# Attention and mixture of experts on one core: first batch prepared alone, zero fills in two parts, maximum's rows on ScalarE's queue, biases added by VectorE

## Chip, cores and metric

One core of a Trainium2 chip runs the whole program, one launch. The metric is the device time of one execution in microseconds (us). The engines are TensorE (PE in the profile, with PEld for its weight loads), VectorE (DVE), ScalarE (ACT), GpSimd (POOL) and SyncE (SP, here only an issuer of DMAs). They run in program order each and meet at semaphores.

## What is computed

Eight batches of 128 channels by 256 tokens. Each goes through a gated cross attention with 16 heads of 8 dimensions, then through a router that picks 8 of 64 experts per row, 64 small gated experts and a shared one.

```python
# per batch b: target = layernorm(x[b]), source = ctx[b], mask[b] (256), SIZE = 128, HEADS = 16, HEAD_DIM = 8
q = Wq @ target + bq ;  k = Wk @ source + bk ;  v = Wv @ source + bv      # 128 x 256 each
dot  = (q_h^T k_h) / sqrt(8) with masked entries at -1e6                 # 16 heads, 256 x 256
x1   = x + tanh(g_xattn) * concat_h(softmax(dot) @ v_h)
h    = layernorm(x1) ;  scores = sigmoid(h @ gate_w.T)                   # 64 experts
top 8 of the best 4 of 8 groups, weights normalised and times 2.5
out  = x1 + tanh(g_ffn) * (sum_k w_k * expert_k(h) + shared(h))
```

## The kernel before, in words

The attention runs over the batches b = 0 to 7 in *periods*. The work of a batch goes down a line of stages:

- `inputs(b)` (POOL) normalises x into `xn` and masks the context into `srcm`; it needs the row statistics `mv1`, `rsq` of DVE and POOL. `project(b)` (PE) makes q and k into the PSUM tile `qkp` and v into `vps` (both in tile `pj`), with eight matmuls: four real ones and four with one contracted row, which add the biases out of `bias`.
- q and k are split into three bf16 parts: `first_part` (ACT), `first_rest` (DVE), `second_part` (ACT), `last_part` (POOL), into `parts`. `stage_values` (ACT) copies v to `Vz` (aliased on tile `W`).
- `stack(b)` (SP) writes `parts` to `parts_d` in HBM by one DMA of 384 KB, waits for it, and reads it back by 14 DMAs into the stacked operands `Qst`, `Kst` (aliased on tile `YG`): twelve of parts and two of mask rows (`mrows_d`). `stack(b)` begins only when all of `stack(b-1)` has landed (semaphore `stacked`).
- `scores(b, n)`, n = 0 to 15 (PE, L949) gives scores into `ps`; `maxima` (DVE, L705) takes the row maxima `mx`. After n = 15, `split_max` (DVE), `transpose_max` (PE) and `max_rows` (ACT, L552) turn the maxima into 48 rows `mt`, and `stack_max(b)` (SP, L304) puts them into three more rows of `Qst` by three DMAs of 8 KB.
- `scores_t(b, n)` (PE, L970) gives the transposed scores with the maximum already taken off, `probs` (ACT, L567) the exponentials `PT`, `attend` (PE, L984) the product with v in `pav`, `out_tokens` (L994), `normalise_out` and `residual` the result, and then come the row norm, the router, the slots of the chosen experts, and the scatter of the rows to `tok_rows` in HBM (POOL, L445).

Period b holds `scores_t(b)`, `scores(b+1)`, `project(b+3)` and the router of b-1 side by side; so the fetch runs `AHEAD` = 4 batches deep. Nothing but the written order sets who comes first on an engine. SP's order before the periods is `stack(0)`, `stack(1)`, `stack(2)`, `stack_max(0)`, the shared expert's weights `shw`; in a period `stack(b+3)`, then `stack_max(b+1)`. PE's order at a period's start is `out_tokens(b-1)`, `scores(b+1, 0)`, `scores(b+1, 1)`, `project(b+3)`, then `scores_t(b, 0)`.

`tok_rows` has to be filled with zeros first: `fill_rows` (POOL, L375) sends 512 KB per DMA, 19 of them in one go before period 0 and two more in each later period. `take_index(b)` waits for its share of them.

After the periods come the shared expert and 92 tiles of 128 rows, each with its expert's weights (lines 1107 to 1129 on PE). The change does not touch that part.

Of the kernel before, what the change touches and what calls it, by code (L numbers as in the profile page):

```python
# [6 lines left out]
HEADS, HD = 16, 8  # L7
# [33 lines left out]
FILL_FIRST = 16 * ((E + NBUF + FILL_ROWS) // NBUF)  # L41
FILL_SIGNAL = 16 * (FILL_ROWS // NBUF)
# [32 lines left out]
def build(nc, x, ctx_in, mask, gx, gf, cst, wsm, bv, eb, wexp, wdown, wshared, out):  # L75
# [8 lines left out]
    with ctx:  # L84
# [12 lines left out]
        bias = sb("bias", [1, 3, C])  # L97
# [3 lines left out]
        ones = sb("ones", [P, P])  # L101
# [16 lines left out]
        mk = sb("mk", [1, T])  # L118
# [118 lines left out]
        names = """const_in x_in src_in mask_in pool_ready dve_order ve1_ready rs1_ready tanh_ready bias_ready xn_ready p0_ready r1_ready p1_ready  # L237
# [20 lines left out]
        def _(sp):  # L258
            for dst, s in ((cs[:, :], cst), (ws[:, :], wsm), (bias[:, :, :], bv),
# [3 lines left out]
            sp.dma_start(ysh[:, :, :].rearrange("p b t -> p (b t)"),  # L263
                         mask.rearrange("b t -> (b t)").unsqueeze(0).broadcast_to([P, B * T])).then_inc(S["mask_in"], 16)
            sp.dma_start(xall[:, :, :], x.rearrange("b c t -> c b t")).then_inc(S["x_in"], 16)
            sp.dma_start(x1all[:, :, :], ctx_in.rearrange("b c t -> c b t")).then_inc(S["src_in"], 16)
# [31 lines left out]
            def stack_max(b):  # L298

                sp.wait_ge(S["mt_ready"], b + 1)  # L300
                sp.nop(nofuse=True)
                for i in range(PARTS):
                    row = Qst[ROWS + i:ROWS + i + 1, b % AHEAD, :, :]
                    sp.dma_start(row, mt[i * HEADS:(i + 1) * HEADS, :]).then_inc(S["max_stacked"], 16)  # L304

# [53 lines left out]
        def _(pool):  # L359
            nc.gpsimd.memset(zeros[:, :], 0.0).then_inc(S["pool_ready"], 1)  # L360
            nc.gpsimd.memset(powc[:, :], -0.5).then_inc(S["pool_ready"], 1)
            pool.wait_ge(S["pool_ready"], 2)
            pool.wait_ge(S["ve1_ready"], 1)
            nc.gpsimd.tensor_tensor(rs1[:, :], ve1[:, :], powc[:, :], ALU.pow).then_inc(S["rs1_ready"], 1)
# [83 lines left out]
            for b in range(AHEAD - 1):  # L448
                inputs(b)
                last_part(b)  # L450
# [754 lines left out]
```

## Time and profile before

| | us |
|---|---|
| Median of 3 runs | 757.08 (756.99 to 760.37) |
| The profiled execution | 756.91 |
| its span in the trace | 754.6 |
| first `scores_t(0)` on PE | 115.93 |
| last scatter landed, first expert rows fetched | 423.35 |
| mean TensorE clock granted | 0.838 of full |

The page that the profiler makes of one execution lists busy time by engine, the span in 40 slices, the DMA queues, the chain of work that ended last, the costliest groups of instructions, and the DMA issues. The trace behind it can be asked for the instructions in order of time (the timeline), for the chain in order of time, and for busy time by stretch. Each timeline row gives start, length, engine, source line, operation, tiles, count, and in brackets how long the engine idled before it and what released it. "SPq" is a DMA issued on SP's queue, and its length is the issue, not the transfer.

### The profile page before, as it was taken

The numbers are of one execution on the slowest core, as the hardware profiler recorded it, in microseconds if no ns is written. First come the engines' busy times: TensorE is split into PE (matmuls) and PEld (weight loads), VectorE is DVE, ScalarE is ACT, GpSimd is POOL, SyncE is SP. The second block draws the span as 40 slices with busy tenths as digits, with TensorE's granted clock in tenths as the row PEclk, the third lists the DMA queues.
The fourth block names the chain that finished last, engine by engine and source line by source line (L and its number), as shares of the span: only waits on it lengthen the run. The fifth ranks groups of instructions, "written<-read, shape, count | busy, mean of one in ns | idle before, by whom it ended". The sixth has DMA issues, their size and how long they took to land.

```text
span 754.6 us, 9956 instructions
## 1 busy us (share of the span) xinstructions
PE 521.3 (69%) x2442; PEld 300.5 (40%) x2442; DVE 304.7 (40%) x846; ACT 172.4 (23%) x396; POOL 330.8 (44%) x518
## 2 busy tenths in 40 slices
PE   0348408578786874796859878878788877777850
PEld 0223204334343432343324645545555544454530
DVE  7305105375647464557344133333332332323324
ACT  0010004243323242333411222222211211121210
POOL 0234201034838372766876400000317577847574
PEclk9999999776556555655559999999999999999995
DMA  5045982442533343221121587787889889979892
GB/s 194 2 83 123 385 235 58 56 119 47 113 89 92 102 102 92 79 78 64 58 110 48 174 252 245 244 262 238 269 265 275 275 269 281 280 251 283 265 282 71
DMA packets 74220, 128.42 MB, mean 170 GB/s; under 512 B 10505, under 2 KB 43530, under 8 KB 72786
## 3 DMA queue, kind: packets, MB, share of 16 engines
q1 hardware_dynamic: 62722, 92.97, 43.9%
q0 software_dynamic: 11184, 34.88, 13.2%
q8 instruction: 12, 0.20, 0.1%
q10 hardware_dynamic: 288, 0.26, 0.1%
q14 instruction: 14, 0.11, 0.1%
HBM read 86.42 MB, written 41.45 MB: 169 GB/s over the span
## 4 chain that ended last, share of the span: by engine, by line
DMA 34%; PE 20%; SPq 17%; DVE 11%; issue 9%; POOL 6%; ACT 2%; POOLq 0%; DVEq 0%
DMA XR<-tok_rows 17%; DMA YG<-mt 8%; PE pav L984 4%; DVE mx L705 4%; PE pt L1129 3%; DMA YG<-mrows_d 3%; SPq L326 3%; SPq L325 3%; PE ps L949 3%; DMA parts_d<-parts 3%; PE pt L970 3%; POOL tok_rows L445 2%; SPq L333 2%; SPq L338 2%; SPq L291 2%
## 5 line engine op out<-in xcount | busy, mean ns | idle before, releaser
L705 DVE TENSOR_REDUCE mx<-ps 128x2 f32<-128x512 f32 x128 | 85.8, 687 | 110.6 <-PE ps L949 108.7
L1114 PE MATMUL ps<-W,XT 128*128 128x352 f32 x356 | 122.2, 466 | 0.3 <-ACT XT L603 0.3
L567 ACT ACTIVATE PT<-pt 128x512 f32<-128x512 f32 x128 | 75.1, 596 | 145.9 <-PE pt L970 145.1
L970 PE MATMUL pt<-YG 79*128 79x256 bf16 x256 | 73.0, 393 | 48.7 <-DMA YG<-mt 47.7
L949 PE MATMUL ps<-YG 76*128 76x256 bf16 x256 | 73.8, 395 | 27.9 <-DVE mx L705 25.0
L1129 PE MATMUL pt<-W,INTT 88*128 88x256 f32 x352 | 91.2, 381 | 0.0
L884 DVE COPY YR<-pt 128x256 f32<-128x256 f32 x88 | 37.4, 425 | 120.9 <-PE pt L1129 120.9
L1107 PE MATMUL pj<-cs,XR 128*128 128x128 f32 x180 | 39.6, 303 | 63.3 <-DMA XR<-tok_rows 62.9
L508 POOL TENSOR_TENSOR poolpad<-powc 128x1 f32<-128x1 f32 x32 | 5.9, 198 | 163.2 <-DMA tok_rows<-YR 163.0
L445 POOL DMA_INDIRECT tok_rows<-h,idx x64 | 63.8, 997 | 18.4 <-issue 16.1
L511 POOL DMA_INDIRECT YG<-tok_rows,idxall x64 | 61.6, 963 | 19.3 <-issue 17.1
L1114 PEld LDWEIGHTS ps<-W,XT 128*128 128x128 f32 x356 | 61.3, 192 | 19.8 <-issue 1.2
L874 DVE TENSOR_TENSOR INT<-SIL,ps 128x176 f32<-128x176 f32 x89 | 30.1, 338 | 94.2 <-ACT SIL L608 94.2
L608 ACT ACTIVATE SIL<-ps 128x176 f32<-128x176 f32 x89 | 28.3, 318 | 170.5 <-PE ps L1114 170.5
L1107 PEld LDWEIGHTS pj<-cs,XR 128*128 128x128 f32 x180 | 18.5, 142 | 112.2 <-DMA XR<-tok_rows 109.4
L1129 PEld LDWEIGHTS pt<-W,INTT 88*128 88x128 f32 x352 | 60.3, 192 | 4.9
L970 PEld LDWEIGHTS pt<-YG 79*128 79x128 bf16 x256 | 30.6, 134 | 78.1 <-DMA YG<-mt 50.4
L984 PE MATMUL pav<-PT,W 128*32 128x256 f32 x512 | 54.1, 563 | 0.7 <-ACT PT L567 0.6
L949 PEld LDWEIGHTS ps<-YG 76*128 76x128 bf16 x256 | 29.3, 130 | 56.0 <-DVE mx L705 44.2
L603 ACT ACTIVATE XT<-pj 128x256 f32<-128x256 f32 x90 | 34.6, 384 | 73.1 <-PE pj L1107 72.5
L394 POOL TENSOR_TENSOR parts<-qkr,parts 128x512 bf16<-128x512 f32 x8 | 9.2, 1154 | 79.2 <-ACT parts L539 79.2
L878 DVE COPY INTT<-pav 88x256 f32<-88x256 f32 x88 | 36.3, 412 | 3.2 <-PE pav L1121 0.5
(176 smaller groups left out, 627.5 us busy)
## 6 DMA issues: line engine op xcount, KB each, us to landing
W<-wexp_dram SPq DMA_DIRECT2D x92, 352.0 KB, 3.4
W<-wdown_dram SPq DMA_DIRECT2D x92, 192.0 KB, 4.2
tok_rows<-zeros POOLq DMA_DIRECT2D x33, 512.0 KB, 10.5
XR<-tok_rows SPq DMA_DIRECT2D x92, 128.0 KB, 3.9
tok_rows<-YR SPq DMA_DIRECT2D x88, 128.0 KB, 3.7
YG<-parts_d SPq DMA_DIRECT2D x72, 64.0 KB
YG<-parts_d SPq DMA_DIRECT2D x24, 192.0 KB
parts_d<-parts SPq DMA_DIRECT2D x8, 384.0 KB, 2.8
```

The costliest lines, as they stand in the source:

```text
L445: pool.indirect_dma_start(tok_rows, bass.IndirectOffsetOnAxis(idx[:, k:k + 1], 0), h[:, b % 2, :], None).then_inc(S["scattered"], 16)
L511: pool.indirect_dma_start(YG[:, b, k, :], None, tok_rows, bass.IndirectOffsetOnAxis(idxall[:, b, k:k + 1], 0)).then_inc(yg_last[k] if b == ...
L567: nc.scalar.activation(PT[:, hp % QUAD, s, :, :], pt[:, n % 2, :].rearrange("p (h t) -> p h t", h=2), ACT.Exp).then_inc(S["probs_ready"], 1)
L705: v.tensor_reduce(mx[:, tt, 2 * u:2 * u + 2], ps[:, n % 2, :].rearrange("p (h s) -> p h s", h=2), AX.X, ALU.max).then_inc(S["s_used"], 1)
L878: v.tensor_copy(INTT[:, n % 2, :, :], pav[0:IH, 0:2 * P].rearrange("p (k c) -> p k c", k=2)).then_inc(S["it_copied"], 1)
L884: v.tensor_copy(YR[:, n, :], pt[:, n % 2, 0:T]).then_inc(S["y_copied"], 1)
L949: last = mm(ps[:, n % 2, a * T:(a + 1) * T], Qst[0:ROWS, b % AHEAD, 2 * u + a, tt * P:(tt + 1) * P], Kst[0:ROWS, b % AHEAD, 2 * u + a, :], ...
L970: last = mm(pt[:, n % 2, a * T:(a + 1) * T], Kst[:, b % AHEAD, head, s * P:(s + 1) * P], Qst[:, b % AHEAD, head, :], start=True, stop=True)
L984: last = mm(pav[j * CT:(j + 1) * CT, half * T:(half + 1) * T], Vz[:, b % AHEAD, s, head_of(hp, a), :], PT[:, hp % QUAD, s, a, :], start=(s ...
L1107: last = tr(pj[:, n % 2, k * P:(k + 1) * P], XR[:, n % NBUF, k * P:(k + 1) * P], ident)
L1114: last = mm(ps[:, n % 2, 0:2 * I], XT[:, n % 2, k, :], W[:, n % NBUF, k * 2 * I:(k + 1) * 2 * I], start=(k == 0), stop=(k == KF - 1))
L1129: last = mm(pt[:, n % 2, 0:T], INTT[:, n % 2, k, :], W[0:IH, n, KF * 2 * I + k * T:KF * 2 * I + (k + 1) * T], start=(k == 0), stop=(k == 1))
```

## The change

1. **First batch alone.** The DMAs of x, context and mask of batch 0 come first on SP's queue, ahead of the constants; the other seven batches follow in three DMAs. DVE takes the statistics of batch 0 first and POOL its `rsq`, `xn`, `srcm`. Most of DVE's memsets move behind `first_rest(0)` into `set_up`. The memset of 15 rows by 8192 of the stack's tile (`YG`) goes from DVE to POOL's start; the one of `zeros` moves behind the three first `last_part`.
2. **Fills spread.** Of the first 21 fills, ten go out in period 0 and eleven in period 1, both after `inputs`; from period 2 on it is two a period as before.
3. **Maximum's rows on ACT's queue.** `stack_max` goes away; ACT issues the three DMAs itself behind its copy to `mt`.
4. **Biases by DVE.** The one-row matmuls, `mk`, `ones` and `stage_values` go away. `add_biases` (DVE) makes `qk` in SBUF out of `qkp` with two instructions of 128x256 and `Vz` out of `vps` with four of 128x64.
5. **Order in a period.** PE does `scores(b+1, 0)` and `(b+1, 1)` ahead of `out_tokens(b-1)`. DVE does `take_slots(b-2)` ahead of `normalise_out(b-1)`, then `add_biases(b+3)`.

SP's queue ahead of the periods, before (stack 2, its mask rows, the maximum's rows of batch 0, the shared weights, stack 3):

```order
L276 DMA parts_d<-parts 128x6x256
L291 DMA YG<-parts_d 8x4096 x3
L292 DMA YG<-parts_d 24x4096
L291 DMA YG<-parts_d 8x4096 x3
L292 DMA YG<-parts_d 24x4096
L291 DMA YG<-parts_d 8x4096 x3
L292 DMA YG<-parts_d 24x4096
L295 DMA YG<-mrows_d 4x16x256 x2
L304 DMA YG<-mt 1x16x256 x3
L314 DMA shw<-wshared_dram 128x2176
L276 DMA parts_d<-parts 128x6x256
```

After, the row `YG<-mt` is missing from this piece and from every later one on SP. ACT's queue of the changed kernel, from the last batch split ahead of the periods to the start of period 1:

```order
L525 ACTIVATE parts<-qk 128x2x256
L529 ACTIVATE parts<-qkr 128x2x256
L542 ACTIVATE mt<-pj 48x256
L546 DMA YG<-mt 1x16x256 x3
L525 ACTIVATE parts<-qk 128x2x256
L561 ACTIVATE PT<-pt 128x512 x7
L529 ACTIVATE parts<-qkr 128x2x256
L561 ACTIVATE PT<-pt 128x512 x9
L542 ACTIVATE mt<-pj 48x256
L546 DMA YG<-mt 1x16x256 x3
L581 ACTIVATE avs<-pav 128x512
```

The three `YG<-mt` left SP's queue, where they stood behind a whole stack, and stand on ACT between the copy to `mt` and the copy to `avs`.

PE at the end of period 0 and the start of period 1, before (`L957` transpose_max, `L984` attend, `L994` out_tokens, `L949` scores, `L929`, `L930`, `L937`, `L938` project):

```order
L957 MATMUL pj<-idb,mparts 48x128 x2
L984 MATMUL pav<-PT,W 32x256 x8
L994 MATMUL pav<-cs,avs 128x128 x4
L949 MATMUL ps<-YG 128x256 x4
L929 MATMUL pj<-xn,ws 128x256
L930 MATMUL pj<-ones,bias 128x256
L929 MATMUL pj<-srcm,ws 128x256
L930 MATMUL pj<-mk,bias 128x256
L937 MATMUL pj<-ws,srcm 128x128
L938 MATMUL pj<-bias,mk 128x128
L937 MATMUL pj<-ws,srcm 128x128
L938 MATMUL pj<-bias,mk 128x128
```

Then `scores_t(1, 0)` follows. The same place after:

```order
L974 MATMUL pj<-idb,mparts 48x128 x2
L1001 MATMUL pav<-PT,W 32x256 x8
L966 MATMUL ps<-YG 128x256 x4
L1011 MATMUL pav<-cs,avs 128x128 x4
L948 MATMUL pj<-xn,ws 128x256
L949 MATMUL pj<-srcm,ws 128x256
L955 MATMUL pj<-ws,srcm 128x128 x2
L987 MATMUL pt<-YG 128x256 x2
```

The four one-row matmuls are gone and the scores went ahead of `out_tokens`.

DVE's start, before:

```order
L657 MEMSET YG 15x8192
L658 MEMSET W 128x4096
L661 MEMSET W 128x8x2x8 x8
L662 MEMSET oneb 128x128
L664 CAST upb<-cs 128x128
L665 CAST idb<-cs 128x128
L666 TENSOR_SCALAR bias<-bias 1x128
L668 TENSOR_SCALAR mrows<-ysh,cs 8x2048
L673 BN_STATS st<-xall 128x6
L674 BN_AGGR mv<-st 128x2
```

All eight pairs of statistics stand together there, behind the memsets. DVE's start after, with `first_in` ahead of the first row and `x_in` behind the last:

```order
L651 BN_STATS st<-xall 128x6
L652 BN_AGGR mv<-st 128x2
L656 TENSOR_SCALAR ve<-mv 128x1
L645 MEMSET W 128x1024
L647 MEMSET W 128x8x2x8 x2
L659 TENSOR_SCALAR bcol<-ws 128x1
L661 TENSOR_SCALAR mrows<-ysh,cs 8x2048
```

The large memset of `YG` is gone, a quarter of `W` is cleared, and seven more pairs of statistics, the second `ve` and then `add_biases(0)` follow these rows.

The diff, cut to its core:

```diff
+FILL_HALF = 10 * NBUF
...
+            for dst, s in ((xall[:, 0, :], x[0, :, :]), (x1all[:, 0, :], ctx_in[0, :, :]),
+                           (ysh[:, 0, :], mask[0:1, :].broadcast_to([P, T]))):
+                sp.dma_start(dst, s).then_inc(S["first_in"], 16)
...
-            stack_max(0)
             sp.dma_start(shw[:, :], wshared).then_inc(S["shw_in"], 16)
             for b in range(B):
                 if b + AHEAD - 1 < B:
                     stack(b + AHEAD - 1)
-                if b + 1 < B:
-                    stack_max(b + 1)
...
+            nc.gpsimd.memset(shared_sb[64:MAX_ROWS, n_stack // 2:n_stack], MINUS_PAIR).then_inc(S["ones_ready"], 1)
+            pool.wait_ge(S["ones_ready"], 1)
...
+            row_scales(0, 1, 0)
+            inputs(0)
+            row_scales(1, B, 1)
             for b in range(AHEAD - 1):
-                inputs(b)
+                inputs(b + 1)
                 last_part(b)
-            inputs(AHEAD - 1)
-            pool.wait_ge(S["stacked"], STACK)
-            fill_rows(0, E + NBUF)
-            fill_rows(E + NBUF, FILL_ROWS)
...
-                if b:
+                if b == 0:
+                    fill_rows(0, FILL_HALF)
+                elif b == 1:
+                    fill_rows(FILL_HALF, E + NBUF + 2 * FILL_ROWS - FILL_HALF)
+                else:
                     fill_rows(b * FILL_ROWS + E + NBUF, FILL_ROWS)
...
                 nc.scalar.activation(mt[:, :], mtp, ACT.Copy).then_inc(S["mt_ready"], 1)
+                act.wait_ge(S["mt_ready"], b + 1)
+                for i in range(PARTS):
+                    row = Qst[ROWS + i:ROWS + i + 1, b % AHEAD, :, :]
+                    act.dma_start(row, mt[i * HEADS:(i + 1) * HEADS, :]).then_inc(S["max_stacked"], 16)
...
+            def add_biases(b):
+                dve.wait_ge(S["qk_proj"], b + 1)
+                if b:
+                    dve.wait_ge(S["r1_ready"], b)
+                v.tensor_scalar(qk[:, 0, :], qkp[:, 0, :], bcol[:, :], None, ALU.add)
+                v.scalar_tensor_tensor(qk[:, 1, :], ysh[:, b, :], ws[:, W_KC:W_KC + 1], qkp[:, 1, :], ALU.mult, ALU.add)\
+                    .then_inc(S["qk_ready"], 1)
+                dve.wait_ge(S["v_proj"], b + 1)
...
                     maxima(b + 1, 0, 2)
+                if b >= 2:
+                    take_slots(b - 2)
                 if prev:
                     normalise_out(b - 1)
+                if new:
+                    add_biases(b + AHEAD - 1)
                 if nxt:
-                    maxima(b + 1, 2, 3)
-                if b >= 2:
-                    take_slots(b - 2)
-                if nxt:
-                    maxima(b + 1, 3, 4)
+                    maxima(b + 1, 2, 4)
...
             for b in range(AHEAD - 1):
+                add_biases(b)
                 first_rest(b)
+                if b == 0:
+                    set_up()
...
-                if prev:
-                    out_tokens(b - 1)
                 if nxt:
                     scores(b + 1, 0)
                     scores(b + 1, 1)
+                if prev:
+                    out_tokens(b - 1)
```

## Rows read from the trace of the kernel before

**Rows 1.** The page: its head.
```profile
span 754.6 us, 9956 instructions
```

**Rows 2.** Timeline, start of the program: start us, length us, engine, line, operation, [idle].
```profile
0.71 0.95 POOL L360 MEMSET zeros<- 128x1024 f32 x1 [0.29 <-POOLq L1197]
...
3.83 0.43 SPq L265 DMA_DIRECT2D xall<-x_dram  x1
...
4.02 6.88 DVE L657 MEMSET YG<- 15x8192 f32 x1 [1.76 <-issue]
...
19.57 0.41 DVE L673 BATCH_NORM_STATS2 st<-xall 128x6 f32<-128x256 f32 x1
...
25.31 1.69 POOL L364 TENSOR_TENSOR rs<-ve,powc 128x8 f32<-128x8 f32 x1 [23.60 <-DVE ve L675]
...
37.75 0.60 ACT L535 ACTIVATE parts<-pj 128x512 bf16<-128x512 f32 x1
...
39.89 1.15 POOL L394 TENSOR_TENSOR parts<-qkr,parts 128x512 bf16<-128x512 f32 x1 [10.14 <-ACT parts L539]
```

**Rows 3.** The page, DMA issues: count, KB each, median us from issue to landing.
```profile
xall<-x_dram SPq DMA_DIRECT2D x1, 1024.0 KB, 9.5
```

**Rows 4.** The chain that ended last: start us, us, what (first DMA of stacks 1, 2).
```profile
60.65 2.75 DMA parts_d<-parts
...
81.30 13.07 DMA parts_d<-parts
```

**Rows 5.** Timeline, from the first scores to the first transposed scores.
```profile
64.25 1.03 PE L949 MATMUL ps<-YG 76*128 76x256 bf16 x4
...
78.47 0.38 ACT L552 ACTIVATE mt<-pj 48x256 bf16<-48x256 f32 x1 [11.79 <-PE pj L957]
...
104.75 1.89 SPq L304 DMA_DIRECT2D YG<-mt  x3
...
115.93 0.61 PE L970 MATMUL pt<-YG 79*128 79x256 bf16 x2 [26.42 <-DMA YG<-mt]
```

**Rows 6.** Timeline of POOL: the first 19 fills.
```profile
70.09 10.28 POOL L375 DMA_DIRECT2D tok_rows<-zeros  x19
```

**Rows 7.** Timeline, ends of periods 0, 2, 4, 5 (ACT) and next starts (PE).
```profile
133.70 0.38 ACT L552 ACTIVATE mt<-pj 48x256 bf16<-48x256 f32 x1 [0.50 <-PE pj L957]
...
147.16 0.61 PE L970 MATMUL pt<-YG 79*128 79x256 bf16 x2 [6.71 <-DMA YG<-mt]
...
205.05 0.38 ACT L552 ACTIVATE mt<-pj 48x256 bf16<-48x256 f32 x1 [0.57 <-PE pj L957]
...
217.98 0.61 PE L970 MATMUL pt<-YG 79*128 79x256 bf16 x2 [2.08 <-DMA YG<-mt]
...
283.08 0.38 ACT L552 ACTIVATE mt<-pj 48x256 bf16<-48x256 f32 x1 [0.45 <-PE pj L957]
...
295.65 0.61 PE L970 MATMUL pt<-YG 79*128 79x256 bf16 x2 [9.15 <-DMA YG<-mt]
...
320.75 0.38 ACT L552 ACTIVATE mt<-pj 48x256 bf16<-48x256 f32 x1 [0.45 <-PE pj L957]
...
324.32 0.61 PE L970 MATMUL pt<-YG 79*128 79x256 bf16 x2
```

**Rows 8.** Timeline of PE at the start of period 3: out_tokens, project.
```profile
206.73 1.11 PE L994 MATMUL pav<-cs,avs 128*128 128x128 f32 x4 [0.72 <-ACT avs L588]
...
208.49 1.06 PE L929 MATMUL pj<-xn,ws 128*128 128x256 f32 x2
...
212.93 0.80 PE L937 MATMUL pj<-ws,srcm 128*128 128x128 f32 x2
```

**Rows 9.** Timeline of DVE early in period 3.
```profile
219.99 0.68 DVE L785 TENSOR_TENSOR match<-slot,slots 128x512 f32<-128x512 f32 x1
...
221.19 0.47 DVE L697 SCALAR_TENSOR_TENSOR x1all<-pmi,tg,xall 128x256 f32<-128x256 f32 x1
```

**Rows 10.** Busy by stretch: PE, PEld, DVE, ACT, POOL, granted clock, DMA share, GB/s.
```profile
325.00:330.00 5.00, 4.21 (x19) 2.13 (x17) 4.83 (x14) 2.94 (x5) 2.16 (x4) 0.50 0.01 3
```

More of the change, by code:

```diff
@@ L651, in _, with clear_values, statistics @@
             step = order.step
[L652 to L662 removed]
+            def clear_values(par):
+                step(v.memset(Vz[:, par, :, :, :], 0.0))
+                for n in range(2):
+                    ins = v.memset(values_of(par, n, HD), 1.0)
+                    step(ins)
+            def statistics(b):
+                step(v.bn_stats(st1[:, :], xall[:, b, :]))
+                step(v.bn_aggr(mv1[:, b, :], st1[:, :]))
+            dve.wait_ge(S["first_in"], 48)
+            statistics(0)
+            v.tensor_scalar(ve1[:, 0:1], mv1[:, 0:1, 1], EPS, None, ALU.add).then_inc(S["ve1_ready"], 1)
+            clear_values(0)
             dve.wait_ge(S["const_in"], 16 * 6)
[L664 to L666 removed]
+            step(v.tensor_scalar(bcol[:, :], ws[:, W_QC:W_QC + 1], HD ** -0.5, None, ALU.mult))
             dve.wait_ge(S["mask_in"], 16)
@@ L670, in _, with set_up @@
             dve.wait_ge(S["x_in"], 16)
-            for b in range(B):
-                step(v.bn_stats(st1[:, :], xall[:, b, :]))
-                step(v.bn_aggr(mv1[:, b, :], st1[:, :]))
-            v.tensor_scalar(ve1[:, :], mv1[:, :, 1], EPS, None, ALU.add).then_inc(S["ve1_ready"], 1)
-            dve.wait_ge(S["tanh_ready"], 1)
+            for b in range(1, B):
+                statistics(b)
+            v.tensor_scalar(ve1[:, 1:B], mv1[:, 1:B, 1], EPS, None, ALU.add).then_inc(S["ve1_ready"], 1)
+            def set_up():
+                for par in range(1, AHEAD):
+                    clear_values(par)
+                for dst, val in ((gtop, -3.0e38), (cnt, 0.0), (lim, 0.0), (base, 0.0), (ntile, 0.0), (zer64, 0.0), (ecols, 0.0)):
+                    step(v.memset(dst[:], val))
+                step(v.memset(etab[0:1, TILES:TILES + NBUF], 0))
+                step(v.memset(oneb[:], 1.0))
+                step(v.tensor_copy(upb[:, :], cs[:, C_UP:C_UP + P]))
+                step(v.tensor_copy(idb[:, :], ident))
+                dve.wait_ge(S["tanh_ready"], 1)
             def normalise_out(b):
@@ L924, in project @@
                 if b:
-                    pe.wait_ge(S["r1_ready"], b)
-                else:
-                    pe.wait_ge(S["bias_ready"], 1)
-                for n, (rhs, w, row) in enumerate(((xn, W_Q, ones[0:1, 0:1].broadcast_to([1, T])), (srcm, W_K, mk[:, :]))):
-                    mm(qkp[:, n, :], ws[:, w:w + C], rhs[:, :], start=True, stop=False)
-                    last = mm(qkp[:, n, :], bias[:, n, :], row, start=False, stop=True)
-                last.then_inc(S["qk_proj"], 1)
+                    pe.wait_ge(S["qk_ready"], b)
+                mm(qkp[:, 0, :], ws[:, W_Q:W_Q + C], xn[:, :], start=True, stop=True)
+                mm(qkp[:, 1, :], ws[:, W_K:W_K + C], srcm[:, :], start=True, stop=True).then_inc(S["qk_proj"], 1)
                 if b:
@@ L936, in project @@
                 for s in range(2):
-                    mm(vps[:, s, :], srcm[:, s * P:(s + 1) * P], ws[:, W_V:W_V + C], start=True, stop=False)
-                    last = mm(vps[:, s, :], mk[:, s * P:(s + 1) * P], bias[:, 2, :], start=False, stop=True)
+                    last = mm(vps[:, s, :], srcm[:, s * P:(s + 1) * P], ws[:, W_V:W_V + C], start=True, stop=True)
                 last.then_inc(S["v_proj"], 1)
```

87 lines of the change are left out of this document (33 added, 54 removed).

## The prediction

> **What bounds the kernel now.** I read the chain that ended last in order of time, then the timeline around each long piece of it, then busy time by stretch. The span is 754.6 us [rows 1] and 756.91 us is the execution's own time, so 2.3 us lie outside; the median of the runs is 757.08, so the profiled execution stands for them within 0.2 us. From 423 us on the expert tiles run, which the change leaves alone. What is left is a front of 116 us and seven turns from one period to the next.
>
> In the front a line of single steps runs: batch 0 is split until 39.89 + 1.15 = 41.04 [rows 2], stack 0 takes until 60.65, stack 1 until 81.30 [rows 4]. The maximum's rows of batch 0 lie ready at 78.47 + 0.38 = 78.85, but SP issues them at 104.75, since stack 2 stands ahead of them, and TensorE starts the first transposed scores at 115.93 after 26.42 us of idleness [rows 5]. Stack 2 was slow besides: its first DMA took 13.07 us where that of stack 1 took 2.75 [rows 4], with the 19 fills of 70.09 to 80.37 [rows 6] in flight.
>
> At a turn, I count from the copy to `mt` (M) to the first transposed scores (S): 13.46, 12.93 and 12.57 us into periods 1, 3 and 5, and 3.57 into period 6 [rows 7]. Into 2 and 4, read the same way, it is 8.44 and 13.30. Into period 6 no stack is in SP's queue, so 3.57 us is what the three small DMAs need on a free queue; elsewhere they stand behind a stack's 14, or TensorE is in the long `project`.
>
> **The front, part by part.** VectorE decides when batch 0 is ready. Its `add_biases(0)` stands behind the statistics of the other seven batches, so behind the arrival of x. Before, x was issued at 3.83 [rows 2] as SP's eighth DMA and landed 9.5 us later [rows 3], at 13.3. Now three more issues of 0.43 and 0.24 MB more stand ahead of it, so I take 14.5 (13.3 to 16). Eight pairs of statistics and `ve` ran from 19.57 to 25.31, 5.74 us, about 0.7 a pair [rows 2], so seven end near 19.5. Two biases of 128x256 out of PSUM are new; the nearest row is the residual of that shape, 0.47 us [rows 9], so q and k are ready at 20.6. From there the four steps of the split took 37.75 to 41.04, 3.3 us [rows 2]; four bias instructions of a quarter of that shape, under 0.47 each and most of it beside ScalarE's first part, add 0.3. Batch 0 is split at 24.2, 16.8 us sooner.
>
> GpSimd has slack in that. `zeros` with 1024 elements a row took 0.95 us, so 8192 take 7.6 us by its rate and VectorE took 6.88 for them [rows 2]; from about 1 us it ends at 8.6. The first power took 1.69 [rows 2]; with three more steps of at most that it is through by 15.4, and with a projection of 3.7 (below) at 19.1, ahead of 20.6. `set_up` on VectorE (part of what ran between 4.02 + 6.88 = 10.90 and 19.57 before [rows 2], so under 8.7 us) delays batch 1 to about 34, but stack 1 cannot start before stack 0 has landed.
>
> Stack 0 took 60.65 - 41.04 = 19.6 us. So it lands at 43.8, stack 1 at 63.4 (a fill-free 19.6 as well; before it was 20.65), stack 2 at 83. The maximum of batch 0 is out 78.85 - 64.25 = 14.6 us after the first scores [rows 5], at 58.4, and ScalarE sends the rows at once; even with 5 us more than the 3.57 they are there by 67. What is late next is stack 1, because TensorE now has `scores(1, 0)` and `project(3)` ahead of `scores_t(0)`: 1.0 us for the scores [rows 5], then 1.06 for each of two real pairs of records and 0.80 for each of two short ones, 3.7 us [rows 8] in place of twice that. 63.4 + 4.7 = 68.1. The first transposed scores start 48 us sooner.
>
> **The turns.** ScalarE issues three DMAs ahead of `avs`. SP took 1.89 us for three [rows 5], so `out_tokens` moves from M + 1.7 [rows 7, 8] to about M + 3, with the two scores, 1.0 at most, ahead of it instead of behind. With `out_tokens` 0.9 to 1.1 and the shorter `project` 3.7, TensorE is through at about M + 7.5. VectorE in the meantime takes the slots (about 1.1 us), then the output, then the biases, which end about 1 us after S, before the third maximum is wanted; that costs nothing while TensorE needs 7.5 us, and about 1 us if it runs at double clock.
>
> When do the rows land? The lower bound is 3.57 us [rows 7], the upper the 12.6 to 13.5 of now. I take 5 to 7.5, near the lower end, because ScalarE's queue holds nothing else, and the 384 KB that took 10 us longer under fills are sixteen times these 24 KB. So the rows hide behind `project`: 7.5 into periods 1 to 4, 4.2 into 5, 3.9 into 6 (the three issues cost 0.3 there). Against 13.46, 8.44, 12.93, 13.30, 12.57 and 3.57 that saves 6.0 + 0.9 + 5.4 + 5.8 + 8.4 - 0.3 = 26.2 us.
>
> The Trainium skill speaks against this: "DMA: Bandwidth & Descriptors", section "Issuing engines are not separate DMA queues", says that DMAs of all issuers share the same 16 engines and that a second issuer saves only issue time. Its section "Queues, rings and completion order" says that each engine takes turns between the rings of different issuers, which would let small rows pass a long stack. The first alone would leave the 12.57, the second gives about 4.
>
> **The rest.** `take_slots` leaves the body of periods 2 to 6, where its 0.68 us [rows 9] lay on the chain each time: 5 x 0.7 = 3.5 us. From the last turn (into period 7) the chain is GpSimd's slots and scatters, whose start doesn't move against M: nothing. Taking `stage_values` and `mk` off ScalarE and GpSimd gives nothing either, both wait there.
>
> **Sum.** 48.0 + 26.2 + 3.5 = 77.7. 754.6 - 77.7 + 2.3 = **679 us**.
>
> **Rivals.**
>
> *Fills meet stack 3.* Ten fills go out about 12 us into period 0, behind `inputs(4)`, so near 80, and hold the engines to about 94 (half of what 19 held), just when stack 3 begins (83); its first DMA then takes 13 instead of 2.75, and the stack lands at 83 + 10.3 + 19.6 = 113, while eleven more fills start near 106. Scores of batch 3 want it at the turn into period 2, about 118. If the second fills stretch it by their own 10 us and the rows of two turns by some more, 12 us are lost: 691. For it: the 13.07 [rows 4]; against it: the 5 us of slack.
>
> *The small rows still wait for the stack.* Then the 26.2 us of the turns stay lost, not the front: 705. For it: all rows show one queue only; against it: 3.57 with a free queue. This is the Trainium skill's first rule above, which no row here shows or refutes.
>
> *The clock stays up.* TensorE is granted half its clock (1.2 of 2.4 GHz) in long stretches of the periods, as from 325 to 330 [rows 10]. Before, it idled up to 9.15 us at a turn [rows 7]. If shorter turns let the full clock last into the body, about 3.5 us of each of five bodies fall away (no more, for VectorE's 16 maxima and the router remain): 662. Against it: into period 6 there was no idle time to speak of [rows 7], and yet 325 to 330 ran at 0.50 with TensorE busy 4.21 of 5 us [rows 10].
>
> *Slower: GpSimd's memset.* The stack's tile on 15 rows is a new instruction there. It decides once it ends after about 16 us; from then on each microsecond delays everything. At 94 us, 11 ns an element against the 0.93 of `zeros`, the gain is gone; at 100 us the time would be 763. Against it: nothing in the rows is near that rate.
>
> **How the numbers follow.** Forecast 0.61 (667 to 695 with its bounds), clock 0.15, fills 0.12, rows still waiting 0.09, memset 0.02, other 0.01. The range 658 to 702 takes the forecast, the fills and most of the clock case; left out are the waiting rows, the memset and the clock case's far end, not 2 in 10. About 0.5%, 4 us, is what a measurement can tell from no change: faster 0.97, same 0.01, slower 0.02.
>
> **What would show it.** The first transposed scores near 68, right behind stack 1, with TensorE's wait ending on `YG<-mrows_d` and not on `YG<-mt`; the three small DMAs on ACT's queue; M to S near 7.5 and 4; `match` in front of the period's first transposed scores. Wrong would be: a first split later than 28, a wait for `mt` above 8 us into period 5, a wait of scores for stack 3, or a body (S to the next M) longer than the 25.1 us of period 5 [rows 7] because of the biases on VectorE.

## The result, and the profile after

| | before | after |
|---|---|---|
| median of 4 runs | 757.04 us (756.43 to 760.37) | 690.82 us (688.14 to 693.10) |
| after / before | | 0.9116, 95% interval 0.9073 to 0.9158 |
| profiled execution, its span | 756.91, 754.6 | 693.1, 690.8 |

The time fell by 66 us, 8.8%. Forecast was 679. In the profiled executions 63.8 us of span were won where 77.7 were worked out.

The page's head, to be read against [rows 1]:

```profile
span 690.8 us, 9862 instructions
```

I cut the trace at the same marks as before: S is a period's first transposed scores, M the copy to `mt` that ends it. All marks come from the timelines of PE and ACT.

| piece of the span | before | after | won | forecast |
|---|---|---|---|---|
| up to the first S | 115.93 | 68.41 | 47.5 | 48.0 |
| turns M to S into periods 1 to 6 | 13.46, 8.44, 12.93, 13.30, 12.57, 3.57 | 8.03, 7.43, 9.76, 9.87, 12.35, 3.55 | 13.3 | 26.2 |
| bodies S to M of periods 0 to 6 | 17.77, 22.91, 26.54, 25.28, 26.52, 25.10, 27.30 | 14.13, 32.84, 23.17, 25.50, 24.04, 24.51, 26.00 | 1.2 | 3.5 |
| from the last M on | 402.98 | 401.21 | 1.8 | 0 |

The front came out as worked out. Timeline of the front (start, length, engine, line, what; idle time before it and what ended it), answering to [rows 2, 5]:

```profile
24.96 1.15 POOL L388 TENSOR_TENSOR parts<-qkr,parts 128x512 bf16<-128x512 f32 x1
...
61.49 0.38 ACT L542 ACTIVATE mt<-pj 48x256 bf16<-48x256 f32 x1 [11.67 <-PE pj L974]
...
65.02 1.03 PE L966 MATMUL ps<-YG 76*128 76x256 bf16 x4 [3.57 <-DMA YG<-mrows_d]
...
68.41 0.64 PE L987 MATMUL pt<-YG 79*128 79x256 bf16 x2
```

Batch 0 is split at 26.11, the maximum's rows leave at 61.9, stack 1 has landed at 65.02, and TensorE reaches the transposed scores with no wait for the rows at all. [Rows 5] had 26.42 us of idleness there.

The turns did not come out. The end of periods 2, 4 and 5, from the timelines of SP, ACT and PE, to be read against [rows 7]:

```profile
152.27 0.76 SPq L299 DMA_DIRECT2D YG<-mrows_d  x2
...
154.01 0.38 ACT L542 ACTIVATE mt<-pj 48x256 bf16<-48x256 f32 x1 [1.19 <-PE pj L974]
154.42 2.63 ACTq L546 DMA_DIRECT2D YG<-mt  x3
...
163.77 0.61 PE L987 MATMUL pt<-YG 79*128 79x256 bf16 x2 [2.35 <-DMA YG<-mt]
...
223.50 0.83 SPq L299 DMA_DIRECT2D YG<-mrows_d  x2
...
223.59 2.92 ACTq L546 DMA_DIRECT2D YG<-mt  x3
...
235.53 0.61 PE L987 MATMUL pt<-YG 79*128 79x256 bf16 x2 [7.21 <-DMA YG<-mt]
...
260.04 0.38 ACT L542 ACTIVATE mt<-pj 48x256 bf16<-48x256 f32 x1 [0.50 <-PE pj L974]
...
263.59 0.39 PE L987 MATMUL pt<-YG 79*128 79x256 bf16 x2
```

Into period 3 the rows land 6.7 us after ScalarE's last issue, into period 5 9.0 us after it (223.59 + 2.92 to 235.53). Into period 6, with no stack under way, nothing waits for them. In all three turns from 3 to 5 transposed scores start 11.5 to 12.0 us behind the start of the stack's last issue (152.27, 187.64, 223.50 to S): about when the stack ends, it seems. The trace also keeps every DMA packet with its queue. There the rows' last packet ends at 163.2, 198.7 and 235.0, the last of the period's two fills at 164.7, 200.1 and 236.7, and the stack's last at 165.1, 200.5 and 237.2: the three transfers end within about 2 us of one another, so the times alone do not say which of them holds the rows.

The bodies hide a loss: without period 1 they gave 11.2 us, and period 1 took 9.9 of it back. Timelines of POOL, ACT and PE there, and one piece of the chain that ended last:

```profile
78.21 5.54 POOL L370 DMA_DIRECT2D tok_rows<-zeros  x10
...
99.32 0.63 ACT L525 ACTIVATE parts<-qk 128x512 bf16<-128x512 f32 x1 [12.85 <-DMA parts_d<-parts]
...
100.49 0.61 PE L987 MATMUL pt<-YG 79*128 79x256 bf16 x2 [8.47 <-ACT PT L561]
```

```profile
85.99 13.25 DMA parts_d<-parts
```

The ten fills lie in front of the write-out of batch 3's parts, which takes 13.25 us as stack 2's took 13.07 under fills [rows 4]. ScalarE may not overwrite `parts` before that, so `first_part(4)` waits 12.85 us, with all exponentials behind it, and TensorE stands 8.47 us.

What the bodies of periods 2 and 4 gained goes with TensorE's clock. Busy time by stretch (PE, PEld, DVE, ACT, POOL; then granted clock, DMA share, GB/s), bodies of periods 2 and 4, first of before, then of after:

```profile
178.51:205.05 26.54, 21.77 (x124) 11.24 (x128) 17.60 (x49) 10.71 (x20) 20.49 (x36) 0.54 0.31 76
256.56:283.08 26.52, 21.90 (x124) 11.31 (x128) 17.42 (x49) 10.72 (x21) 18.65 (x33) 0.53 0.33 84
```

```profile
130.84:154.01 23.17, 17.17 (x125) 8.85 (x127) 17.98 (x52) 10.79 (x21) 19.64 (x33) 0.72 0.58 135
199.14:223.18 24.04, 17.96 (x124) 9.29 (x128) 16.88 (x46) 10.40 (x20) 18.15 (x33) 0.72 0.29 83
```

The granted clock (0.50 is 1.2 GHz, 1.00 is 2.4; these bodies mix the two) rose from 0.54 and 0.53 to 0.72, and TensorE's busy time for as much work fell by 4.6 and 3.9 us. VectorE's hardly moved; its biases lie for the most part ahead of S, outside these stretches (in period 4 from 195.97 to 197.68).

One wait is new. From the list of waits of after (us in total, times, longest):

```profile
POOL slotp L432 <- DMA tok_rows<-zeros: 29.0, 4, 10.5
```

GpSimd waits for a period's fills at the head of the next, since VectorE hands it the slots earlier. Whether that, the fills or the stack costs the missing 14 us, the list does not tell.

### The profile page after: what moved, and what is told of

It is laid out like the page before. It is cut to its first block, busy times and chain, and to the rows that moved or that the text cites. A ratio compares the mean times of both kernels' runs of the same rounds, so it can differ in the third digit from the quotient of the medians.

```text
span 690.8 us, 9862 instructions
## 1 busy us (share of the span) xinstructions
PE 484.0 (70%) x2378; PEld 286.4 (41%) x2378; DVE 311.2 (45%) x896; ACT 168.6 (24%) x380; POOL 334.6 (48%) x513
## 3 DMA queue, kind: packets, MB, share of 16 engines
q0 software_dynamic: 11184, 34.88, 14.4%
## 4 chain that ended last, share of the span: by engine, by line
DMA 37%; SPq 18%; PE 14%; POOL 14%; issue 10%; DVE 5%; ACT 1%; ACTq 0%; POOLq 0%; DVEq 0%
DMA XR<-tok_rows 17%; DMA tok_rows<-zeros 6%; DMA YG<-mrows_d 5%; POOL tok_rows L439 5%; PE pt L1146 4%; SPq L319 4%; SPq L318 4%; DMA parts_d<-parts 3%; SPq L331 3%; SPq L326 2%; SPq L338 2%; PE pav L1001 2%; PE pj L1124 2%; PE pt L987 2%; DMA tok_rows<-h,idx 2%
## 5 line engine op out<-in xcount | busy, mean ns | idle before, releaser
L966 PE MATMUL ps<-YG 76*128 76x256 bf16 x256 | 69.7, 376 | 40.2 <-DVE mx L724 23.8
L1146 PE MATMUL pt<-W,INTT 88*128 88x256 f32 x352 | 93.0, 387 | 0.0
L987 PE MATMUL pt<-YG 79*128 79x256 bf16 x256 | 68.7, 373 | 21.8 <-DMA YG<-mt 12.3
L966 PEld LDWEIGHTS ps<-YG 76*128 76x128 bf16 x256 | 26.8, 123 | 69.3 <-DVE mx L724 42.1
L1138 PE MATMUL pav<-cs,INT 128*88 128x128 f32 x176 | 34.5, 277 | 0.8 <-DVE INT L896 0.8
```

The source lines that it names most:

```text
L966: last = mm(ps[:, n % 2, a * T:(a + 1) * T], Qst[0:ROWS, b % AHEAD, 2 * u + a, tt * P:(tt + 1) * P], Kst[0:ROWS, b % AHEAD, 2 * u + a, :], ...
L987: last = mm(pt[:, n % 2, a * T:(a + 1) * T], Kst[:, b % AHEAD, head, s * P:(s + 1) * P], Qst[:, b % AHEAD, head, :], start=True, stop=True)
L1146: last = mm(pt[:, n % 2, 0:T], INTT[:, n % 2, k, :], W[0:IH, n, KF * 2 * I + k * T:KF * 2 * I + (k + 1) * T], start=(k == 0), stop=(k == 1))
```

## The experiments

Theories after the result: **A**, the maximum's rows share the DMA engines with a stack and land when it does, whichever queue they are on. **B**, it is the two fills in flight that hold them. **C**, the ten fills cost period 1 its 10 us through the write-out of parts. **D**, GpSimd's new wait for fills costs time. Runs were made on several chips, on which the kernel before took 759.65 to 760.97 in the median, so ratios to it are compared (changed kernel: 0.9116).

| run | median us | ratio, 95% interval |
|---|---|---|
| rows on SP again | 724.3 | 0.9549 (0.9488 to 0.9609) |
| ten fills behind stack 3's write | 692.13 | 0.9115 (0.9058 to 0.9171) |
| last part earlier | 681.41 | 0.8985 (0.8912 to 0.9057) |
| later fills before the scatters | 693.59 | 0.9140 (0.9083 to 0.9196) |
| before, rows on ScalarE's queue alone | 736.67 | 0.9697 (0.9638 to 0.9755) |
| biases by one-row products again | 699.92 | 0.9214 (0.9153 to 0.9275) |
| stack read back behind the rows | 675.67 | 0.8880 (0.8817 to 0.8942) |
| first 21 fills spread | 687.53 | 0.9067 (0.9003 to 0.9132) |
| both cures | 670.42 | 0.8833 (0.8739 to 0.8926) |
| both, and batch 0 before the statistics | 657.65 | 0.8664 (0.8572 to 0.8756) |

### Rows on SP again

```diff
-                act.wait_ge(S["mt_ready"], b + 1)
-                for i in range(PARTS): ... act.dma_start(row, mt[...])
+            def stack_max(b): ... sp.dma_start(row, mt[...])
...
                     stack(b + AHEAD - 1)
+                if b + 1 < B:
+                    stack_max(b + 1)
```

> The changed kernel with one part undone: the three DMAs of the maximum's rows are issued by SP again, each period's behind that period's stack. If the rows on ScalarE's queue pass the stack (the forecast), the 26 us of the turns and some 17 us of the front (the rows then stand behind stack 2, which lands at 85.5 in the changed kernel, where the first transposed scores start at 68.4) come back: about 735. If the rows land with the end of the stack whichever queue they are on, as the turns into periods 3, 4 and 5 suggest (transposed scores at 163.8, 199.1 and 235.5, each some 11.5 to 12 us after the stack's last issue at 152.3, 187.6 and 223.5), only the front and the turn into period 1 get worse, and the turns into 3, 4 and 5 stay within 2 us of what they are: about 715.

Timeline of PE, first transposed scores of periods 0, 1 and 3:

```profile
85.71 0.61 PE L994 MATMUL pt<-YG 79*128 79x256 bf16 x2 [17.74 <-DMA YG<-mt]
...
122.48 0.61 PE L994 MATMUL pt<-YG 79*128 79x256 bf16 x2 [16.79 <-DMA YG<-mt]
...
195.98 0.61 PE L994 MATMUL pt<-YG 79*128 79x256 bf16 x2 [8.20 <-DMA YG<-mt]
```

The front loses 17.3 us (85.71 - 68.41) and the turns are 20.44, 14.20, 11.85, 13.02 and 13.66. Into 1 and 2 that is 12.4 and 6.8 us more than with ScalarE's queue, into 3 to 5 only 2.1, 3.2 and 1.3, within about what A allowed (the 3.2 is past its 2). The time lies between the two expectations: A fits the late turns, and for the early ones, where a whole stack stood ahead on SP, the own queue is worth a great deal.

### The later fills moved, and the stack moved

Behind `row_scale`, ahead of five scatters, go the two fills of each period from 2 on:

```diff
                 if b:
                     row_scale(b - 1)
+                if b >= 2:
+                    fill_rows(b * FILL_ROWS + E + NBUF, FILL_ROWS)
```

> The changed kernel with one move: the two fills of periods 2 to 7 go out right behind the row scale, about 20 us sooner, and not at the end of GpSimd's period. GpSimd's wait for fills at the head of the next period (8.0, 7.9 and 10.5 us in periods 3 to 5) must be gone. If the fills hold the maximum's rows at the turns, the turns into 3 to 5 shorten by 2.4, 2.4 and up to 8: 680 or less. If the stack holds them, the turns stay, and only what GpSimd's late scatters cost is won: 686 to 690; nothing at all if the scatters lie beside other work.

GpSimd's waits for fills in periods 3 to 5 are gone (0.3 us, for VectorE, in their place), and the turns are 10.65, 10.77 and 12.51, no shorter. The chain that ended last names the rows there:

```profile
152.18 9.02 DMA YG<-mt
...
188.86 9.13 DMA YG<-mt
...
222.95 10.87 DMA YG<-mt
```

So the fills are not needed for the delay: with none in flight, 24 KB take 9 to 11 us. That does not single out the stack yet, for GpSimd, no longer waiting, issues three scatters of 128 KB beside the rows (from 156.51 to 160.18 at the first of these turns). D falls at this size, since the time did not move either (0.914).

Then the stack starts sooner instead, by making the last part ahead of three scatters:

```diff
-                    scatter(b - 2, 3, TOP)
-                    keep_tiles(b - 2)
+                    scatter(b - 2, 3, 5)
                 if b + AHEAD - 1 < B:
                     last_part(b + AHEAD - 1)
+                if b >= 2:
+                    scatter(b - 2, 5, TOP)
+                    keep_tiles(b - 2)
```

> The changed kernel with one move: GpSimd makes the last part of the new batch behind five of the eight scatters and not behind all eight and the four steps on the tables, so that each stack starts about 5 us sooner (in periods 2 to 4). If the rows of the maximum land when the stack ends, the turns into periods 3, 4 and 5 shorten by 2.4, 2.4 and 5: the time falls by 8 to 10 us, to about 682. If it is the two fills of each period that hold the rows, these keep their distance to the rows and the time stays at 689 to 692.

Stacks 6 and 7 started 12.7 and 13.6 us before M in place of 8.5 and 6.6, and the turns into 4 and 5 were 8.70 and 7.97 in place of 9.87 and 12.35. Stack 5, started 10.7 before M in place of 8.6, gave 10.65 into 3 in place of 9.76. So the three turns won 4.7 us, half of what A said, though the time (0.8985) met A's figure: the bodies of periods 3, 5 and 6 were 1.7 to 2.6 us shorter at a higher granted clock (after 0.62, 0.61, 0.53; here as below), and the stall of period 1 was 6.28 us. Busy by stretch, those three bodies:

```profile
163.50:187.14 23.64, 18.26 (x124) 9.54 (x128) 17.36 (x46) 10.39 (x21) 18.83 (x32) 0.71 0.42 100
...
228.22:250.99 22.77, 18.37 (x124) 9.82 (x128) 15.43 (x45) 9.99 (x20) 16.99 (x32) 0.69 0.21 78
254.53:277.92 23.39, 18.10 (x125) 9.44 (x128) 17.05 (x51) 9.89 (x19) 17.81 (x34) 0.71 0.19 68
```

The DMA packets show why it was half. The stack's last packet now ends at 160.8, 193.0 and 224.2, and the rows' last comes 2.0, 2.3 and 3.2 us behind it (162.8, 195.3, 227.4), while the fills go on to 164.0, 196.2 and 227.4. So rows do not land with the stack as such, and once it is out of the way the fills seem to hold them a little. The two moves together speak against B as the whole cause, without settling A.

### The stack read back behind the rows

The direct trial of A: nothing of SP's may be in flight beside the rows.

```diff
                 sp.wait_ge(S["parts_out"], 16 * (b + 1))
                 sp.nop(nofuse=True)
+                if b >= AHEAD - 1:
+                    sp.wait_ge(S["max_stacked"], 16 * PARTS * (b - 1))
+                    sp.nop(nofuse=True)
```

> The changed kernel with one wait more on SP: each new stack (from the fourth on) writes its parts out as before, but reads them back only when the rows of the next maximum have landed, so that nothing of SP's is in flight beside the rows. It isn't needed before the turn after that. If rows land late because they share the engines with a stack, the turns into 3, 4 and 5 become 7.5, 7.5 and 4.5 to 5.5 in place of 9.8, 9.9 and 12.4: about 680. If the two fills in flight are what holds the rows, or the way itself on ScalarE's queue, the turns stay within 1 us and the time at 689 to 693; if the stack is then late one turn on, it is over 695.

Timelines of ACT, SP and PE at the ends of periods 2, 3 and 4:

```profile
152.46 0.38 ACT L545 ACTIVATE mt<-pj 48x256 bf16<-48x256 f32 x1 [1.91 <-PE pj L977]
...
157.72 0.95 SPq L298 DMA_DIRECT2D YG<-parts_d  x3
...
159.24 0.38 PE L990 MATMUL pt<-YG 79*128 79x256 bf16 x2
...
181.92 0.38 ACT L545 ACTIVATE mt<-pj 48x256 bf16<-48x256 f32 x1 [1.56 <-PE pj L977]
...
186.65 0.95 SPq L298 DMA_DIRECT2D YG<-parts_d  x3
...
188.54 0.63 PE L990 MATMUL pt<-YG 79*128 79x256 bf16 x2
...
210.32 0.38 ACT L545 ACTIVATE mt<-pj 48x256 bf16<-48x256 f32 x1 [0.67 <-PE pj L977]
...
214.47 0.61 PE L990 MATMUL pt<-YG 79*128 79x256 bf16 x2
214.49 0.95 SPq L298 DMA_DIRECT2D YG<-parts_d  x3
```

SP's first read of the stack marks the landing of the rows: 5.3, 4.7 and 4.2 us after M. The turns are 6.78, 6.62 and 4.15, where 9.76, 9.87 and 12.35 stood, and the later stack made nobody wait. These three turns give 14.4 us, against the 17.9 that the ratio fell by (0.0236 x 757). In the profiled executions shorter bodies of periods 1, 3 and 4 (at a clock of 0.66, 0.85 and 0.81 in place of 0.58, 0.62 and 0.72) add some 9 us, and the turns into 1 and 2 and the stretch from the last M take about 6 back. The main half of A is shown: it is the stack's reads that hold the rows, and one added wait on SP brings 0.9116 down to 0.8880. The two fills were still in flight, and the rows' last packet ends with theirs (157.3, 186.2 and 213.5 against 157.3, 186.0 and 213.2), so B is no more than a small part of it. Whether stack and rows share engines or memory, no run separates.

### The ten fills moved, and spread

```diff
+                if b == 1:
+                    pool.wait_ge(S["parts_out"], 16 * AHEAD)
+                    fill_rows(0, FILL_HALF)
                 if b:
                     row_scale(b - 1)
...
-                if b == 0:
-                    fill_rows(0, FILL_HALF)
-                elif b == 1:
+                if b == 1:
```

> The changed kernel with one move: the ten fills of period 0 wait until the parts of batch 3 are written out, and go out at the head of GpSimd's period 1. If the 8.5 us of idleness of TensorE early in period 1 come from ScalarE's first part of batch 4, which waits for that write (13.25 us under the ten fills, 2.75 without), the write takes about 2.8, the idleness is gone and the time falls by 7 to 10 us, to about 682. If the fills only do the same harm later (stack 3 or the rows of the turn into period 2 late by ten fills), the time stays at 689 to 692.

The write of batch 3's parts takes 4.38 us and the body of period 1 24.76 in place of 32.84, so C holds for the place. But the time stays, for period 2 now takes 35.79 in place of 23.17. Timelines of ACT, POOL and PE there:

```profile
124.08 0.63 ACT L526 ACTIVATE parts<-qk 128x512 bf16<-128x512 f32 x1 [6.06 <-DMA parts_d<-parts]
...
133.80 0.20 POOL L432 TENSOR_TENSOR slotp<-slots,zeros 128x8 f32<-128x8 f32 x1 [16.26 <-DMA tok_rows<-zeros]
...
139.67 0.60 ACT L536 ACTIVATE h<-x1all,nm,rs 128x256 f32<-128x256 f32 x1 [8.71 <-POOL nm L394]
140.32 0.69 PE L1026 MATMUL pmi<-cs,h 128*128 128x128 f32 x2 [9.34 <-ACT h L536]
```

Twenty-one fills now come within 18 us (90.3 to 107.8), the next write-out stands behind them, and GpSimd waits 16.26 us before it can make the row scale on which ScalarE and TensorE hang. Here D is real, once its wait is long enough. A further run spreads them: eight as soon as the inputs are there, four at the head of period 1, nine at its end.

```diff
+            fill_rows(0, 8 * NBUF)
+            last_part(0)
             row_scales(1, B, 1)
...
+                if b == 1:
+                    pool.wait_ge(S["max_stacked"], 16 * PARTS * 2)
+                    fill_rows(8 * NBUF, 4 * NBUF)
```

> The changed kernel with the first 21 fills spread otherwise: 8 go out once the inputs have landed (near 18 us, where no stack is under way), 4 at the head of period 1 behind the rows of its maximum, 9 at that period's end; the two of each later period go out behind the row scale. If the 10 us lost in period 1 (or, with the ten fills moved behind stack 3, in period 2) are the price of ten or more fills in a row against the write-out of a batch's parts, ScalarE's and TensorE's idleness there is gone in both periods: 680 to 684, less 2 at most for stack 0 beside the first eight. If spreading only moves the wait again, 689 to 693.

The bodies of periods 1 and 2 are 21.47 and 22.27: the loss of period 1 is gone and does not come back in period 2, and ScalarE's wait for the write is 2.99 us in place of 12.85, which shows C. It does not show the whole 10 us: with the later fills, the last part or the stack moved (0.9140, 0.8985, 0.8880), the ten fills and a write of 13.05 to 13.09 us stayed and that body took 28.57 to 29.26, so some 4 us of the 32.84 are not the write's. The time gained little in the median (687.53; the profiled execution, 681.7, is the fastest, the slowest took 691.21). Some of the gain is lost in the front, for the eight early fills now lie in front of stack 0. From the chain that ended last:

```profile
24.89 8.18 DMA parts_d<-parts
...
145.43 9.82 DMA YG<-mt
```

The first write takes 8.18 us, the first S comes at 73.25, and the turns into 3 and 4, 11.46 and 12.11, wait for the rows beside a stack as before.

### Two parts of the change by themselves

The kernel before, with nothing but the rows on ScalarE's queue:

> The kernel before with one part alone: the three DMAs of the maximum's rows go out on ScalarE's queue, right behind the copy to mt. The front no longer waits behind stack 2 (rows ready at 78.85, stack 1 landed at 81.3), so the first transposed scores start some 26 to 30 us sooner, near 88. If the rows pass the stack at every turn, 26 us more are won: about 703. If they land with the stack's end at the turns into periods 3 to 5, only 2 to 3 us a turn are won there (as between the changed kernel and its version with the rows on SP: 2.1, 3.2 and 1.3) and some 5 at the turn into 1: about 718 to 725.

```diff
-            stack_max(0)
...
-                if b + 1 < B:
-                    stack_max(b + 1)
...
                 nc.scalar.activation(mt[:, :], mtp, ACT.Copy).then_inc(S["mt_ready"], 1)
+                act.wait_ge(S["mt_ready"], b + 1)
+                for i in range(PARTS): ... act.dma_start(row, mt[...])
```

The first S comes at 88.43, 27.5 sooner, as expected. The turns give nothing in sum: 15.21, 12.01, 12.65, 13.48 and 9.44 into 1 to 5. Only one of them still ends on the rows, into period 5:

```profile
274.30 0.61 PE L963 MATMUL pt<-YG 79*128 79x256 bf16 x2 [4.37 <-DMA YG<-mt]
```

All my expectations were too low (736.67): under the rows lay TensorE's own turn, the long `project` with `out_tokens` behind three issues of ScalarE, some 12 to 15 us. The rows' queue and TensorE's shorter turn pay only together.

The changed kernel, with the one-row products back:

```diff
-                mm(qkp[:, 0, :], ws[:, W_Q:W_Q + C], xn[:, :], start=True, stop=True)
+                    mm(qkp[:, n, :], ws[:, w:w + C], rhs[:, :], start=True, stop=False)
+                    last = mm(qkp[:, n, :], bias[:, n, :], row, start=False, stop=True)
...
-                if new:
-                    add_biases(b + AHEAD - 1)
```

> The changed kernel with one part undone: the biases come from one-row products on TensorE again, ScalarE stages the values, and VectorE adds nothing. The project of each turn into periods 1 to 4 takes 7.4 us in place of 3.7. If TensorE's work sets the turns, they lengthen by 3.7 each and the front by some 3: about 708. If the rows' landing sets the turns into 3 and 4 (TensorE waits 2.4 us for them there), those lengthen by 1.3 only, and what VectorE is spared (six instructions a period, ahead of ScalarE's first part, which waits 3.3 to 3.8 us for them) comes back in the bodies: 693 to 700. A time below 690 would say that VectorE pays more for the biases than TensorE did.

Timeline of PE at the turn into period 1:

```profile
95.48 1.06 PE L943 MATMUL pj<-xn,ws 128*128 128x256 f32 x2
96.47 1.22 PE L944 MATMUL pj<-ones,bias 1*128 1x256 f32 x2
97.62 1.22 PE L943 MATMUL pj<-srcm,ws 128*128 128x256 f32 x2
...
101.37 0.80 PE L951 MATMUL pj<-ws,srcm 128*128 128x128 f32 x2
102.09 0.79 PE L952 MATMUL pj<-bias,mk 1*128 1x128 f32 x2
102.82 0.39 PE L984 MATMUL pt<-YG 79*128 79x256 bf16 x1
```

A one-row product costs as much as a full one here (1.22 us for two against 1.06 and 1.22, and 0.79 against 0.80). The turns into 1 and 2 are 12.71 and 12.42 in place of 8.03 and 7.43, the front 3.7 longer (72.14); into 3 to 5, where the rows had set the time, next to nothing is lost (8.37, 10.17, 11.81). The net cost is 7.4 us by ratio (0.0098 x 757; the intervals just touch), less than the 13.4 us lost in the front and at these turns, because period 1 comes later: ScalarE's first part starts at 103.25 with the slow write through, and that body takes 24.22 in place of 32.84.

### Both cures, and one more step

> Both cures together: from batch 4 on a stack is read back only when the rows of the next maximum have landed, and the first 21 fills go out in three lots, 6 at the program's start, 6 at the head of period 1 behind its rows, 9 at its end; later ones behind the row scale; the shared weights are loaded after the last stack and not beside stack 2. If the 12 us between forecast and result were two separate losses (rows sharing the engines with a stack at the turns into 3 to 5, and fills in a row ahead of a write-out of parts in period 1), the gains add: turns near 5, 8, 7, 7 and 4.2, and a body of period 1 near 21.5 in place of 28.6, so 675.7 - 10 = about 666. If the first six fills hold up the loading of x and the constants by as much as eight held up stack 0 in the version with spread fills (5 us), about 671. If the two losses hide each other, it stays at 675.

```diff
+                if b >= AHEAD:
+                    sp.wait_ge(S["max_stacked"], 16 * PARTS * (b - 1))
...
+            fill_rows(0, 6 * NBUF)
             row_scales(0, 1, 0)
...
+                if b == 1:
+                    pool.wait_ge(S["max_stacked"], 16 * PARTS * 2)
+                    fill_rows(6 * NBUF, 6 * NBUF)
```

670.42: the turns are 6.33, 6.94, 5.18, 6.37 and 3.80, the body of period 1 23.79. Both losses of the changed kernel are smaller, and the time meets the second figure (671) with the price that it allowed for: under six early fills x lands later, and stack 0 has landed at 50.2 in place of 45.0. That the two gains add is not shown, since the interval overlaps that of the stack's wait alone (0.8880), and the bodies of periods 2 and 3 were longer than there (25.24 and 25.14 in place of 22.82 and 22.68). From the chain:

```profile
7.07 13.59 DMA xall<-x_dram
```

Last, batch 0 is split before the other batches' statistics:

```diff
+            add_biases(0)
+            first_rest(0)
             dve.wait_ge(S["mask_in"], 16)
             v.tensor_scalar(mrows[:, :], mall, ...)
             dve.wait_ge(S["x_in"], 16)
             for b in range(1, B):
                 statistics(b)
```

> The version with both cures, and batch 0 really first: VectorE adds its biases and takes its first rest as soon as the projection is there (12.5 us in the changed kernel), ahead of the mask rows and of the seven other batches' statistics (15.7 to 20.7), and GpSimd makes its last part ahead of the second power. If the stacks, one behind the other, set the front, stack 0 starts near 18 in place of 26.2 and everything after it moves by 8 us: about 658. If stack 0 is then held up by the arrival of x, of the second input and of the six fills, up to 18 or more, only 3 to 5 us are won: about 662. If batch 1 becomes late instead, because its statistics stand behind batch 0's steps, the first transposed scores don't move.

From the chain:

```profile
5.25 9.79 DMA gates<-gf_dram
...
20.85 2.01 DMA mrows_d<-mrows
23.00 2.74 DMA parts_d<-parts
```

Stack 0 starts at 23.00 where it had started at 31.13, the first S comes at 64.28 in place of 72.45, and the time is 657.65, ratio 0.8664: faster than both kernels, by 100 us and by about 34 (0.0452 x 757). The 658 was met although stack 0 did not start near 18: it started about 5 us later than reckoned in both versions, and the 8 us between them are left. The constants land at 15.04 under six fills, at 10.9 in the changed kernel without; whether some of the front is still to be had there, no run shows.

## Why the prediction was right, and where not

**The front: right, to half a microsecond in the sum, with one step off and some luck.** 68.1 was worked out, 68.41 measured. Stack 1 was the next late thing, as said, and TensorE's wait there ends on `YG<-mrows_d`. The split of batch 0 was 1.9 us late (26.11 for 24.2): the second power and the inputs of batch 1 (20.75 to 25.0 on GpSimd) stand ahead of `last_part(0)`, and the second power waits for the seventh statistics (20.49). The forecast left both out of GpSimd's line: its 19.1 was the projection of batch 0. Stack 0 with 18.9 us in place of 19.6, and 3.4 us in place of 4.7 from stack 1 to S, happened to make it good again.

**The turns: the step that failed** is "I take 5 to 7.5, near the lower end, because ScalarE's queue holds nothing else". The rows landed 9.8, 9.9 and 12.4 us after M at the turns into 3 to 5. Of the 26.2 us, 13.3 came; 8.15 of the lack lie into period 5, 2.3 and 2.4 into 3 and 4. The bounds (3.57 and 12.6 to 13.5) held it, and the sign named for it, a wait above 8 us into period 5, did not show (TensorE waited 7.21 there). But the value between the bounds was taken by the wrong row: 3.57 had no stack beside it, and what I saw as a queue was in part the traffic beside it. With the stack kept away, the same rows need 4.2 to 5.3 us and the turns are 6.78, 6.62 and 4.15, near the 7.5, 7.5 and 4.2 of the forecast: the mechanism was right for a free DMA, and a free DMA is what the change did not provide. The Trainium skill's rule that I had set against this ("DMA: Bandwidth & Descriptors", section "Issuing engines are not separate DMA queues") is borne out at these three turns: beside a stack the other issuer was worth 1.3 to 3.2 us, near SP's 1.89 for three issues. Where a whole stack stood ahead in SP's order, in the front and into periods 1 and 2, it was worth 17.3, 12.4 and 6.8 us, far more than issue time, and there the measurement decides. Taking turns between rings let 24 KB end only about 2 us ahead of the stack.

**Rival *Fills meet stack 3*: its time, 691, was met, by another way.** The write did take 13.25 us, but nobody waited for stack 3's scores. ScalarE's `first_part(4)` waited for the write to free `parts`, a step I had not listed as queued behind it, and period 1 lost 9.9 us. The agreement of 691 with 690.8 is partly chance, for the turns lost another 12.9 and the bodies won more than reckoned.

**Rival *The clock stays up*: seen in two bodies, its cause not shown.** Bodies 2 and 4 ran at 0.72 in place of 0.54 and 0.53 and gave 3.4 and 2.5 us, next to the 3.5 a body worked out. Period 3 stayed (0.64 before, 0.62 after) though the turn ahead of it got 3.2 us shorter, period 5 stayed too (0.60, 0.61), and period 1 fell (0.67, 0.58). The two paid for more than half of what period 1 lost. Why some bodies keep the clock and others not stays open; no run was made for it. One execution of each kernel was traced, and over the four runs of the changed kernel the mean clock went from 0.812 (688.14 us, the fastest) to 0.844, so some of such a difference may belong to the execution and not to the change.

**Rival *The small rows still wait for the stack***: true at three turns of five, and far less dear than its 26.2 us, because TensorE's `project` had covered much of the wait.

**The rest.** `match` stands ahead of the period's first transposed scores, in period 4 for one (193.30 against 199.14); what its 3.5 us came to can't be told apart from the clock. Of the bodies with biases only that of period 3, with 25.50, passes the 25.1 that I had named, period 1 aside; with one-row products it took 25.12, so they cost VectorE next to nothing there. GpSimd's memset took 6.92 us for the 7.6 reckoned.

## What to carry to other kernels

A second issuer's queue lets a small urgent transfer out of a program order, not out of the traffic: if it must land at a known point, hold back the bulk transfer that nobody needs yet, by a wait on the urgent one's semaphore. Count for each bulk transfer which buffer it frees and who waits for that buffer, since an engine that works in order carries such a wait to everything behind it. And before crediting a removed wait in full, look for what lies just beneath it: here the turn of TensorE itself, 12 us long under a 13 us wait, so that one part of the change alone gave nothing at the turns.

## What was not expected of the hardware

- 24 KB in three DMAs kept TensorE waiting until 10.7 to 12.5 us after the copy beside a stack, with no fill in flight, and had landed 4.2 to 5.3 us after it with the stack held back.
- Bulk fills of 512 KB stretch a 384 KB write that is issued behind them: 13.25 us with ten ahead of it, 8.18 with eight, 2.74 with none.
- Three DMA issues took ScalarE 2.63 to 3.39 us at the turns into periods 2 to 5 of the changed kernel, where SP had needed 1.89 [rows 5]; in the front ScalarE needed 1.91 too.
- The granted clock of the same body differed from trace to trace, for period 4 from 0.53 to 0.72, for the same products: TensorE was busy 21.90 us at 0.53 and 17.96 at 0.72, and the body was 2.5 us shorter.
